# Two unread bf16 products of 384 columns in each step of a TTT chain on TensorE

**Profiler page.** One profiled execution on the slowest core, in us unless ns is written; L12 is line 12 of the kernel. 1 busy time (PEld: TensorE's weight loads), 2 busy tenths in 40 slices (PEclk: granted clock), 3 DMA queues, 4 the chain that ended last, 5 costly groups with the idle time before them and its releaser, 6 DMA issues. The chain is left out here.

```text
span 1891.2 us, 30754 instructions
## 1 busy us (share of the span) xinstructions
PE 1228.4 (65%) x6915; PEld 732.3 (39%) x6920; DVE 1377.0 (73%) x6982; ACT 674.0 (36%) x1737; POOL 881.9 (47%) x1519
## 2 busy tenths in 40 slices
PE   2647966847878777856557777777777743544342
PEld 1113422312323232322246766767667642312121
DVE  3724443549899898944268888888888863499996
ACT  2412114564555546420313333333333330122322
POOL 1000000129999898950045656656656540025454
PEclk9958978858888979878755555555555556766665
DMA  2002200100000000010700000000000004100000
GB/s 59 1 2 56 66 21 22 33 26 1 0 1 0 1 1 0 1 60 0 98 1 0 0 0 0 0 0 0 0 0 0 0 1 45 21 2 5 6 5 7
DMA packets 73735, 25.66 MB, mean 14 GB/s; under 512 B 55508, under 2 KB 71878, under 8 KB 73206
## 3 DMA queue, kind: packets, MB, share of 16 engines
q1 hardware_dynamic: 73670, 25.00, 6.3%
HBM read 20.80 MB, written 4.19 MB: 13 GB/s over the span
## 5 line engine op out<-in xcount | busy, mean ns | idle before, releaser
L2052 DVE TENSOR_TENSOR_SCAN ls_st<-ls_a,ls_carry,ls_b_ps 128x512 f32<-128x512 f32 x192 | 234.2, 1260 | 25.2 <-ACT ls_a L1965 25.2
L1865 POOL TENSOR_TENSOR ls_qs<-ls_st,ls_qq 128x1024 f32<-128x1024 f32 x96 | 225.2, 2355 | 33.5 <-DVE ls_st L2052 17.9
L1904 PE MATMUL ls_y_ps<-ls_qs,ls_ident 128*128 128x512 f32 x384 | 187.2, 636 | 5.1 <-POOL ls_qs L1865 5.1
L1852 POOL TENSOR_TENSOR ls_a<-ls_sig,ls_nk 128x1024 f32<-128x1024 f32 x72 | 169.1, 2348 | 18.0 <-ACT ls_nk L1950 18.0
L1344 ACT ACTIVATE tc_wb<-tc_state_ps 128x34 f32<-128x34 f32 x257 | 51.1, 199 | 336.1 <-PE tc_state_ps L1332 323.5
L1332 PE MATMUL tc_state_ps<-tc_grad,tc_up 128*64 128x17 f32 x1024 | 164.0, 268 | 0.0
L1965 ACT ACTIVATE ls_a<-ls_a 128x1024 f32<-128x1024 f32 x96 | 100.9, 1055 | 156.8 <-POOL ls_a L1852 116.4
L1332 PEld LDWEIGHTS tc_state_ps<-tc_grad,tc_up 128*64 128x64 f32 x1024 | 153.6, 227 | 0.0
L1320 PE MATMUL tc_p_ps<-tc_wb,tc_ab 128*64 128x17 f32 x512 | 93.5, 263 | 74.2 <-DVE tc_wb L1455 72.5
L1313 PE MATMUL tc_p_ps<-tc_wb,tc_kq 128*64 128x17 f32 x1024 | 107.3, 277 | 30.1 <-ACT tc_wb L1344 30.1
L1904 PEld LDWEIGHTS ls_y_ps<-ls_qs,ls_ident 128*128 128x128 f32 x384 | 81.7, 214 | 113.0 <-issue 103.4
(11 more groups left out here) (432 smaller groups left out, 3623.8 us busy)
## 6 DMA issues: line engine op xcount, KB each, us to landing
moe_w<-in_moe_w SPq DMA_DIRECT2D x34, 192.0 KB, 2.4
turned_scratch<-tp_token SPq DMA_DIRECT2D x8, 256.0 KB, 2.3
l1t_rows<-turned_scratch SPq DMA_DIRECT2D x2, 1024.0 KB, 16.5
emb_ids_i<-in_ids SPq DMA_DIRECT2D x1, 1024.0 KB, 4.5
tp_cos<-in_cos SPq DMA_DIRECT2D x1, 1024.0 KB, 5.1
tp_sin<-in_sin SPq DMA_DIRECT2D x1, 1024.0 KB, 6.9
hidden_scratch<-tf_y SPq DMA_DIRECT2D x2, 512.0 KB, 8.8
tf_tokens<-hidden_scratch SPq DMA_DIRECT2D x2, 512.0 KB, 4.1
```

The costliest lines, as they stand in the source:

```text
L1852: nc.gpsimd.tensor_tensor(a_[p][:], wide(sig[k % 2][:]), nk2[:, 2 * p:2 * p + 2, :], ALU.mult).then_inc(S["pool_a_ready"], 1)
L1865: nc.gpsimd.tensor_tensor(qs[n % QS][:], st[n % ST][:], qq[:, 2 * p:2 * p + 2, :], ALU.mult).then_inc(S["qs_ready"], 1)
L1904: mm = nc.tensor.matmul(y_ps[:], ident[:], qs[n % QS][:, j, :], start=False, stop=(p == PAIRS_N - 1 and j == 1))
L2052: V.tensor_tensor_scan(st[n % ST][:, j, :], a_[p][:, j, :], b_ps[:, j, :], carry[:, k % NT, 2 * p + j:2 * p + j + 1], ALU.mult, ALU.add).t ...
```

**Old kernel.**

| | before |
|---|---|
| median of three runs | 1892.82 us |
| the profiled execution, its time | 1893.18 us |
| its span | 1891.2 us |
| mean granted TensorE clock | 0.684 of 2.4 GHz |
| PE busy | 1228.4 us (65%) |
| DVE (VectorE) busy | 1377.0 us (73%) |
| ACT (ScalarE) busy | 674.0 us (36%) |
| POOL (GpSimd) busy | 881.9 us (47%) |
| the chain, first to last L1332 | 978.1 to 1539.8 us |

**Task.**

```python
def step(carry, inp):                       # 256 times, in order
    W1c, b1c = carry
    xq, xk, xv, et = inp
    Z1 = xk @ W1c + b1c
    grad = ln_l2_bwd(Z1, xv - xk, gamma, beta)
    attn = jnp.tril(xq @ xk.transpose(0, 1, 3, 2))
    b1_bar = b1c - jnp.tril(et) @ grad
    Z1_bar = xq @ W1c - et * attn @ grad + b1_bar
    last_eta = et[:, :, -1, :, None]
    W1n = W1c - jnp.einsum('bhmd,bhme->bhde', last_eta * xk, grad)
    b1n = b1c - jnp.sum(last_eta * grad, -2, keepdims=True)
    out = xq + layer_norm(Z1_bar, gamma, beta)
    return ((W1n, b1n), out)
```

**Patch.** It adds a constant bf16 tile of 384 columns, set once by GpSimd, and a PSUM tile that nothing reads. In each step two products of the constant tile with itself are issued: one behind L1313, ahead of the waits for L1320, and one behind the Gram product at the end of the step, ahead of the waits for the next L1313.

```diff
         terms_ps = s.ps("terms", [RW, 4, DH])
+        still, still_ps = s.sb("still", [D, 384], BF16), s.ps("still", [D, 384])
...
                 for x in (first, *z_part, *grad, *up, *bup):
                     nc.gpsimd.memset(x[:], 0.0).then_inc(S["consts"], 1)
+                nc.gpsimd.memset(still[:], 0.5).then_inc(S["still_set"], 1)
...
                 pe.wait_ge(S["idents"], 2)
+                pe.wait_ge(S["still_set"], 1)
...
                                 nc.tensor.matmul(p_ps[pb][rows_, 0:EXT], kq[b][:, j, half, :], wb[j % 2][:, 0, :],
                                                  start=True, stop=False, skip_group_check=True)
+                            nc.tensor.matmul(still_ps[:], still[:, 0:D], still[:], start=True, stop=True)
...
                             gram(i * 2 + (b + 1), 1 - b, j)
+                            nc.tensor.matmul(still_ps[:], still[:, 0:D], still[:], start=True, stop=True)
```

More of the change, by code:

```diff
@@ L1213, in ttt_chain @@
             "gz_done prod_done prod2_done r2_done root_done gzc_done zr_done mean_done factor_done cr_done w_done "
-            "part_done grad_done state_ready zbar_ready w_stored zbar_stored prep chain_init ones_set").split()}
+            "part_done grad_done state_ready zbar_ready w_stored zbar_stored prep chain_init ones_set still_set").split()}
         CONSTS = 9 + 4
```

**Effect.** Run time went up by 3.1%.

| | before | after |
|---|---|---|
| median, same chip | 1893.27 us | 1952.16 us (1950.82 to 1953.07) |
| ratio | | 1.0307 [1.0289, 1.0325] |
| span of the profiled execution | 1891.2 us | 1948.7 us |
| state products of the chain, first to last start | 978.1 to 1539.8 us (561.7) | 977.6 to 1596.9 us (619.3) |

The chain alone is longer by 57.6 us, which is the whole difference within a microsecond or two. The first fence is from the page after the change: TensorE's busy share in 40 slices, now of 48.7 us, and its granted clock. The slices of the chain read 9 where they read 7, and the clock still reads 5.

A forecast was written before the change was run, and what follows sets the result against it. VectorE was taken to bound the chain, busy 177.94 of 200 us. A gain of 0.15 us a step over 256 steps is 38 us, or 32 us with the clock raised for some 85%: 1861 us, range 1838 to 1903 us.

The forecast's parts named there:

- What bounds the chain before: In the chain's 2.20 us step, VectorE bounds; its only idle time, 0.24 us, is ended by TensorE's product at L1323.
- a disturbed access of VectorE to PSUM: In the chain, the added products might disturb VectorE's PSUM access; with overhang, an alternative cause of 0.06 us a step lost.
- The step that failed: In the chain, 768 more columns per step raise TensorE's clock from 0.50 for some 85% of steps: 32 us saved.
- The second failed step: Before L1313 and L1320, products of about 290 ns, longer at 1.2 GHz, about fit 0.16 and 0.37 us idle.
- What the clock would give: Of TensorE's 0.57 us per chain step, about 0.30 us are weight loads and passes; half, 0.15 us, is given back.
- The way to the other side: In the chain, clock stays 0.50 and products overhang L1313 and L1320: 0.06 us a step, 15 us, 1908 us; slower 0.25.

**Why the prediction was wrong.**

The prediction was 1861 us, faster by a raised clock; measured were 1952.16 us against 1893.27. The main cause: at the 1.2 GHz level of TensorE's clock, which the change did not lift, each added product of 384 columns holds the queue for 0.43 us (500 ns by its record, its tail overlapped). Two of them are 0.86 us a step, where TensorE had 0.53 us idle in three steps of four and none at the right place in the fourth. TensorE became the bound: 198.96 us busy of 200 inside the chain (156.36 before), steps of 2.43 us on average in place of 2.20, and 256 x 0.23 = 59 us, the 1952.16 us measured. The 0.23 us are those of the measured steps; 0.86 less 0.53 would be 0.33 us, but the idle times rest on modelled ends of the records.

- **What bounds the chain before.** The prediction said VectorE, with 0.24 us idle a step behind TensorE's second gradient product. The trace of before bears that out: VectorE is busy 177.94 of 200 us. The prediction also priced a disturbed access of VectorE to PSUM. No such thing shows: its longest operation in a step, which reads PSUM (L1451 before, L1456 after), takes 285 ns in both.
- **The step that failed: 768 more streamed columns a step raise the clock for most of the chain, worth 32 us.** The granted clock stayed at 0.50 in every stretch of the chain. With four added products of 512 columns a step, 2048 columns, it stayed there too, with constant or varied data, on a TensorE never shown idle (2162.6 and 2160.42 us); with eight, 4096 columns, it stood at 1.00. The prediction had compared the chain with one other stage, the scan at 0.86 and 78.88 of 100 us busy, with no amount in between, and had read "more columns" as "enough columns". The Trainium skill, "TensorE: Matmul & The Clock Gate", Part 1 on the clock gate, has the throttled state as the default, which activity releases. The runs with eight and sixteen products agree with it, at 1.00. With four products the chain stayed at 0.50 although TensorE is shown busy 200.00 of 200 us, so a full busy share in the profile did not go with a raised clock. What sets four products apart from eight in this, and amounts between them, were not tried.
- **The second failed step: the products fit about, off the path.** The prediction set 0.16 us of idle before L1313 (z out of the stored state) and 0.37 us before L1320 (the first part of the gradient) against a product of 290 ns at the full clock, longer at 1.2 GHz, and let the overlapping tail pay for the rest. At 1.2 GHz a product measured 0.43 us to the next instruction, its weight load of 103 ns included. The Trainium skill, "TensorE: Matmul & The Clock Gate", section "Back-to-back issue gap", gives columns divided by 1.2 GHz between two products at the throttled clock. For 384 columns that is 320 ns as an estimate, and 0.42 us with the trace's load of 103 ns added; the trace agrees at 0.43 us.
- **One step was taken for all.** The idle times came from a step that was typical for three of four. In the fourth the Gram product waits for the operand `kq`, which GpSimd builds in 2.37 us once a state product has freed the tile; L1313 follows late, and L1320 starts with no idle time. Either product alone cost 21 us (1916.89 and 1916.16 us against 1895.8), nearly all in that step (2.53 and 2.56 us, the others 2.20 to 2.23). With the first product alone and left out of just that step, the kernel took 1898.09 us against 1894.29, ratio 1.0018 [1.0008, 1.0028].
- **The late Gram product does not explain the sum of the two.** With the second product moved ahead of it the long step of 2.88 us vanished, but the steps took 2.45 and 2.39 us in turn and the time was 1950.24 us: with both, TensorE's plain work is the bound.
- **What the clock would give.** The prediction gave back 0.15 us a step, half of 0.30 us, without a row that says half. With the clock at 1.00 the stretch from the first record of the second gradient product to VectorE's next copy took 0.30 us against 0.41, so 0.11 us, or 28 us over 256 steps, if the products that lift the clock cost nothing. What it would give ahead of that stretch these traces cannot show, as the added products fill the queue there. Those tried do not pay: 2045.2 us with eight of 512 columns, 2475.2 us with sixteen. Whether fewer products could hold a clock that a denser start has raised was not tried.
- **The way to the other side** was named rightly: the clock stays, the products overhang. It was priced at 0.06 us a step and 1908 us, against 0.23 us, as the idle time of the step was never set against two products at 1.2 GHz.

**What to carry to other kernels.**

Filler put into an engine's waits has to be priced at the clock that the stage has now, weight load included, and against the step with the least slack in a whole period of the loop, since the overhang is handed on to what stands behind it: one product cost up to 0.03 us in three steps of four and 0.33 us in the fourth. If it is meant to raise the clock, first run a version that is far too dense and look whether the granted clock moves at all, then whether a version that moves it still pays. Here the one that moved it did not: 2045.2 us with eight products, against about 1895 without any. A busy share of 100% in the profile does not say that the clock will rise; with four products it stayed at 0.50.

**What the runs showed of the hardware that was not expected.**

- TensorE shown busy 200.00 of 200 us, with four 512-column bf16 products and the chain's short fp32 products in steps of 3.25 us, kept a granted clock of 0.50 for the whole chain; with eight such products it was 1.00 throughout after its first 15 us or so. Twice the added work made the kernel 117 us faster (one execution each).
- What the products multiplied, 0.5 everywhere or the layer's keys, made no difference at four products a step: 2162.6 and 2160.42 us, both at 0.50.
- A short fp32 record (17 columns, its end modelled) fell only from 268 to 210 ns with the clock doubled, and the distance between two of them from 0.11 to 0.06 us. A 512-column bf16 product cost (4.47 - 2.78) / 8 = 0.21 us of a step at 1.00, from the steps with sixteen and with eight products.
